# A PSUM bank for u, later signs of rounded weights, and a barrier without the transfers of w2

**Profile.** How to read it: one execution, slowest core, us unless ns; L and a number is a source line. 1 busy time by engine, 2 the same in 40 slices (tenths; PEclk the granted TensorE clock), 3 DMA queues, 4 the chain that set the end, 5 groups by cost and what they waited for, 6 DMA issues and landing times.

```text
span 1375.8 us, 18801 instructions; the slowest of 8 cores (1363.1 to 1375.8 us)
## 1 busy us (share of the span) xinstructions
PE 1185.7 (86%) x6171; PEld 610.2 (44%) x6188; DVE 1105.2 (80%) x2303; ACT 815.8 (59%) x1093; POOL 461.4 (34%) x696
## 2 busy tenths in 40 slices
PE   0476888876357889999999999999999999999897
PEld 0354665655122334444444444444444444444342
DVE  1277888886647899999999999999999999888741
ACT  1777665666368866656666666665666666555201
POOL 2134555554435202222332233322332223221333
PEclk9988777789567789999999999999999999999999
DMA  9997788884665010211121111211112100110020
GB/s 203 332 328 253 220 262 259 256 266 162 184 191 190 20 57 16 77 62 47 46 77 47 62 47 46 77 62 46 46 47 77 62 31 31 47 47 31 31 92 32
DMA packets 42116, 153.86 MB, mean 112 GB/s; under 512 B 5028, under 2 KB 5028, under 8 KB 41764
## 3 DMA queue, kind: packets, MB, share of 16 engines
q1 hardware_dynamic: 41588, 150.03, 34.1%
q0 software_dynamic: 432, 2.62, 1.2%
HBM read 121.70 MB, written 33.55 MB: 113 GB/s over the span
## 4 chain that ended last, share of the span: by engine, by line
PE 68%; DVE 13%; ACT 6%; DMA 5%; POOL 4%; issue 3%; SPq 0%; POOLq 0%; ACTq 0%; DVEq 0%
PE pF L768 32%; PE pO L641 28%; DMA stg<-w1T 3%; PE pF L307 2%; POOL kw L486 2%; PE pF L299 2%; PE pF L325 1%; DVE hsc L355 1%; DVE xs L392 1%; DMA xs<-x 1%; PE pO L371 1%; ACT w2q L488 1%; ACT junk L496 1%; PE pF L873 1%; DVE sm L379 1%
## 5 line engine op out<-in xcount | busy, mean ns | idle before, releaser
L641 PE MATMUL pO<-xqT,w1q 128*128 128x512 bf16 x2048 | 502.2, 392 | 17.7 <-ACT hp L647 17.7
L768 PE MATMUL pF<-w2q,h 128*128 128x512 fp8e4 x2048 | 480.2, 380 | 1.1 <-DVE h L757 1.1
L641 PEld LDWEIGHTS pO<-xqT,w1q 128*128 128x128 fp8e4 x2048 | 202.2, 100 | 271.4 <-issue 72.8
L768 PEld LDWEIGHTS pF<-w2q,h 128*128 128x128 bf16 x2048 | 200.5, 98 | 241.4 <-issue 5.7
L647 ACT ACTIVATE hp<-pO 128x512 bf16<-128x512 f32 x256 | 152.0, 594 | 246.9 <-PE pO L641 246.5
L678 DVE SCALAR_TENSOR_TENSOR h<-hp,cwt,h 128x512 bf16<-128x512 bf16 x256 | 229.7, 897 | 0.7
L664 ACT ACTIVATE bt<-hp,cwt 128x512 bf16<-128x512 bf16 x256 | 183.9, 718 | 6.3
L690 ACT ACTIVATE h<-h 128x1024 bf16<-128x1024 bf16 x128 | 134.8, 1053 | 52.7 <-DVE h L683 50.7
L815 POOL TENSOR_SCALAR sm<-sm 128x1 f32<-128x1 f32 (+1 forms) x33 | 17.1, 519 | 367.5 <-DVE sm L801 367.5
L683 DVE TENSOR_TENSOR h<-h,bt 128x512 bf16<-128x512 bf16 x256 | 114.6, 448 | 21.1 <-ACT bt L664 7.8
L671 DVE TENSOR_SCALAR h<-hp,cwt,cbt 128x512 bf16<-128x512 bf16 x256 | 105.3, 411 | 18.7 <-ACT hp L647 18.7
(11 more groups left out here) (139 smaller groups left out, 1470.5 us busy)
## 6 DMA issues: line engine op xcount, KB each, us to landing
stg<-w1T SPq DMA_DIRECT2D x64, 512.0 KB, 13.4
xs<-x SPq DMA_DIRECT2D x32, 512.0 KB, 8.8
stg<-w2T SPq DMA_DIRECT2D x32, 512.0 KB, 7.3
x2c<-xs SPq DMA_DIRECT2D x32, 512.0 KB, 7.6
stgC<-w2T SPq DMA_DIRECT2D x32, 512.0 KB, 7.1
x2r<-x2c SPq DMA_DIRECT2D x31, 512.0 KB, 4.1
out<-yev SPq DMA_DIRECT2D x31, 512.0 KB, 2.9
x2q<-x2c SPq DMA_DIRECT2D x28, 512.0 KB, 3.3
```

What stands on the lines that cost most here:

```text
L641: p_w1[n] = P(lambda e, k=k: e.matmul(bankW1[n % 2], w1q[:, HD * k + 128 * c:HD * k + 128 * (c + 1)], xT[:, :, k, :], start=(k == 0), stop ...
L768: p_w2[m] = P(lambda e, c=c, jj=jj: e.matmul(pb[:, 512 * jj:512 * (jj + 1)], h43[:, ring(32 * f + c), 128 * g:128 * (g + 1)], w2q[:, D * c ...
```

**Starting point.**

| what | before |
|---|---|
| median of 3 runs | 1373.8 us (1373.44 to 1418.46) |
| profiled execution: its own time | 1377.3 us |
| its span on the slowest core (core 4) | 1375.8 us; all cores 1363.1 to 1375.8 us |
| TensorE busy with matmuls | 1185.7 us, 86% of the span |
| VectorE (DVE) busy | 1105.2 us, 80% |
| ScalarE (ACT) busy | 815.8 us, 59% |
| GpSimd (POOL) busy | 461.4 us, 34% |
| chain that ended last, by engine | PE 68%, DVE 13%, ACT 6%, DMA 5%, POOL 4% |

**Computes.**

```python
# per sequence: x is (4096, 1024); layernorms have no weights
xn = layernorm(x)
u  = xn @ W_in.T                                   # 256 states
a_raw, b_raw, c_raw, d_raw = split(silu(xn @ W_sel_in.T) @ W_sel_out.T, 4)
a, b, c, dg = sigmoid(a_raw), tanh(b_raw), tanh(c_raw), sigmoid(d_raw)
h_t = a_t * h_{t-1} + b_t * u_t                    # scan over the tokens
x   = x + layernorm((c * h + d_param * dg * u) @ W_out.T)

# FFN: activations rounded to 8 bits per token, weights to -1, 0, 1 times mean(|w|)
h   = act_quant(layernorm(x)) @ weight_quant(w1).T # 4096 hidden units
h   = silu(depthwise_conv1d(h, conv_w, 3 taps) + conv_b)
out = x + layernorm(act_quant(h) @ weight_quant(w2).T)
```

**Modification.** The projection u gets the PSUM tensor `pT1`; before, it shared columns 1024 to 1535 of `pF` with the pre-activations of a. The second half of the gates waits for the evacuation of a and d of the pair before, where it waited for that of u. The transposes of the first four quantized groups move to `pT0`, and their evacuation is emitted ahead of u's matmuls. The sign of a rounded weight is emitted at the next call of the generator. Three sums of w2 come ahead of the first rounding of w1. A mean is begun in one step and ended in the next. Weight work is called in steps `H` up to 34 alone (98 pieces in all by the code, 109 before). The barrier leaves out the semaphores of the transfers into `stgC`, of which `kqA` now is the fourth buffer. `meanS` and its constants are computed in phase one.

```diff
-    kqA = sb("kqA", D, F32)
+    kqA = stgC[3]
...
         def ln1_T(gi):
-            q.wait("t", v_idb, a_xn[gi], v_t1[gi - 1] if gi else None)
+            q.wait("t", v_idb, a_xn[gi], pT0_free[0])
...
         def usel_mm(b):
             xT = xinT[b % 2]
-            q.wait("t", v_t1[2 * b + 1], d_win, a_ad[b - 1] if b else None)
+            q.wait("t", v_t1[2 * b + 1], d_win, pT1_free[0])
             for n in range(2):
                 for k in range(8):
                     p_u[b] = P(lambda e, n=n, k=k: e.matmul(
-                        pF[:, 1024 + 256 * n:1024 + 256 * (n + 1)],
+                        pT1[:, 256 * n:256 * (n + 1)],
...
         def u_ev(b):
-            a_u[b] = A(lambda e: e.activation(u_sb[b % 2][:, :], pF[:, 1024:1536], AF.Identity),
-                       v_du[b - 2] if b >= 2 else None, p_u[b])
+            pT1_free[0] = a_u[b] = A(lambda e: e.activation(u_sb[b % 2][:, :], pT1[:, :], AF.Identity),
+                                     v_du[b - 2] if b >= 2 else None, p_u[b])
...
             p_bc[b] = quad(0, (2, 3, 4, 5))
-            q.wait("t", a_u[b])
+            q.wait("t", a_ad[b - 1] if b else None)
             p_ad[b] = quad(1024, (0, 1, 6, 7))
...
-        order = ([(0, p) for p in range(32)] + [(h, p) for p in range(32) for h in (1, 2)]
-                 + [(3, p) for p in range(32)])
-        landed = {}
+        order = ([(0, p) for p in range(32)] + [(2, p) for p in range(3)]
+                 + [t_ for p in range(29) for t_ in ((1, p), (2, p + 3))]
+                 + [(1, p) for p in range(29, 32)] + [(3, p) for p in range(32)])
+        landed, p_mean = {}, []
...
-                                  wk_free.get(k - 8 if k < 96 else k - 4 if k >= 100 else None))
+                                  wk_free.get(k - 8 if k < 96 else k - 4 if k >= 100 else None),
+                                  v_xq[3] if k == 99 else None)
...
-        def rounded(k, dst, src, scale, *toks):
-            kf = kw[k % 2]
-            wk_free[k] = G(lambda e: e.tensor_scalar(kf[:, :], src[:, :], scale, rcc,
-                                                     OP.mult, OP.add), kw_free[k % 2], landed[k], *toks)
-            kw_free[k % 2] = A(lambda e: e.activation(dst, kf[:, :], AF.Sign, bias=nrc,
-                                                      saturate=False), wk_free[k])
-            return kw_free[k % 2]
+        n_kw = [0]
+        late = []
+
+        def rounded(k, dst, src, scale, put, *toks):
+            r = n_kw[0] % 2
+            n_kw[0] += 1
+            kf = kw[r]
+            wk_free[k] = t = G(lambda e: e.tensor_scalar(kf[:, :], src[:, :], scale, rcc,
+                                                         OP.mult, OP.add),
+                               kw_free[r], landed[k], *toks)
+
+            def sign():
+                kw_free[r] = A(lambda e: e.activation(dst, kf[:, :], AF.Sign, bias=nrc,
+                                                      saturate=False), t)
+                put(kw_free[r])
+            late.append(sign)
...
         def weight_work():
...
                 S_ = stage(k)[0]
+                while late:
+                    late.pop(0)()
...
         for H in range(NG + 7):
...
+            if p_mean and len(p_mean) - 1 not in v_mean:
+                mean_end(len(p_mean) - 1)
...
             if gq is not None:
-                quant_T(gq, xqmA)
+                quant_T(gq, xqmA, pT0b, pT0_free)
+                quant_Tev(gq, xqT0[:, D * gq:D * (gq + 1)], pT0b, pT0_free)
...
-            next(work, None)
+            if H < NG + 3:
+                next(work, None)
...
-            if gq is not None:
-                quant_Tev(gq, xqT0[:, D * gq:D * (gq + 1)])
...
-            next(work, None)
+            if H < NG + 3:
+                next(work, None)
...
-            if H < 8 or H % 2:
+            if H < 8 or H % 2 and H < NG:
                 next(work, None)
+            if H == NG + 2:
+                mean_late()
 
         for en in ("sy", "v", "a", "g", "t"):
-            q.wait(en, *q.all())
+            q.wait(en, *[t for t in q.all() if t[0][:2] != "wc"])
```

More of the change, by code:

```diff
@@ L116, in build_program @@
     consts = sb("consts", 8, F32)
-    wsum = sb("wsum", 36, F32)
+    wsum = sb("wsum", 128, F32)
     nmean = sb("nmean", NG + 2, F32)
@@ L121, in build_program @@
     xqT0 = sb("xqT0", 4096, BF16)
+    shift = sb("shift", 128, F32)
+    wrap = sb("wrap", 128, F32)
     both_end = place[0]
@@ L168, in build_program @@
     hxq = sb("hxq", 32, BF16)
-    shift = sb("shift", 128, F32)
-    wrap = sb("wrap", 128, F32)
     yev = [sb("yev%d" % k, D, F32) for k in range(2)]
@@ L219, in build_program @@
         q.wait("g", g_idf)
+        g_sh = G(lambda e: e.affine_select(shift[:, :], ones[:, :], [[1, 128]], OP.is_equal, 0.0,
+                                           base=-1, channel_multiplier=-1))
+        g_wr = G(lambda e: e.affine_select(wrap[:, :], ones[:, :], [[1, 128]], OP.is_equal, 0.0,
+                                           base=127, channel_multiplier=-1))
         v_idb = V(lambda e: e.tensor_copy(identb[:, :], identf[:, :]), g_idf)
@@ L236, in build_program @@
         v_mx, a_sq, g_r3, v_a1, a_k, v_xq, p_t2, a_t2 = Z(), Z(), Z(), Z(), Z(), Z(), Z(), Z()
-        pT1_free = [None]
+        pT0_free, pT1_free = [None], [None]
         a_junk = [None]
@@ L290, in ln1_Tev @@
             dst = xinT[b % 2].ap().rearrange("p (k t) -> p k t", k=8)[:, :, 128 * s:128 * (s + 1)]
-            v_t1[gi] = V(lambda e: e.tensor_copy(dst, pT0b[:, :, :]),
+            pT0_free[0] = v_t1[gi] = V(lambda e: e.tensor_copy(dst, pT0b[:, :, :]),
                          p_sel[b - 2] if b >= 2 else None, p_t1[gi])
@@ L436, in quant_x, with quant_T, quant_Tev @@
                          p_t2[gi - 1] if gi else None, a_k[gi])
-        def quant_T(gi, xqm):
-            q.wait("t", v_xq[gi], pT1_free[0])
+        def quant_T(gi, xqm, bank, free):
+            q.wait("t", v_xq[gi], free[0])
             for c in range(8):
                 p_t2[gi] = P(lambda e, c=c: e.transpose(
-                    pT1b[:, c, :], xqm[:, 128 * c:128 * (c + 1)], identb[:, :]),
+                    bank[:, c, :], xqm[:, 128 * c:128 * (c + 1)], identb[:, :]),
                     inc=(c == 7))
-        def quant_Tev(gi, dst, *toks):
-            pT1_free[0] = a_t2[gi] = A(lambda e: e.activation(
-                dst.rearrange("p (k t) -> p k t", k=8), pT1b[:, :, :], AF.Identity),
+        def quant_Tev(gi, dst, bank, free, *toks):
+            free[0] = a_t2[gi] = A(lambda e: e.activation(
+                dst.rearrange("p (k t) -> p k t", k=8), bank[:, :, :], AF.Identity),
                 p_t2[gi], *toks)
@@ L483, in rounded, with mean_begin @@
-        def rounded(k, dst, src, scale, *toks):
-            kf = kw[k % 2]
-            wk_free[k] = G(lambda e: e.tensor_scalar(kf[:, :], src[:, :], scale, rcc,
-                                                     OP.mult, OP.add), kw_free[k % 2], landed[k], *toks)
-            kw_free[k % 2] = A(lambda e: e.activation(dst, kf[:, :], AF.Sign, bias=nrc,
-                                                      saturate=False), wk_free[k])
-            return kw_free[k % 2]
+        def mean_begin(parts, k):
+            at = 64 * k
+            t = V(lambda e: e.reduce_sum(wsum[:, at + 32:at + 33], wsum[:, at:at + 32], AX), *parts)
+            p_mean.append(P(lambda e: e.matmul(pT0[:, 0:1], ones[:, :], wsum[:, at + 32:at + 33],
+                                               start=True, stop=True), t, pT0_free[0]))
@@ new lines, in mean_end @@
+        def mean_end(k):
+            pT0_free[0] = t = V(lambda e: e.tensor_scalar(
+                wcons[:, 2 * k:2 * k + 1], pT0[:, 0:1], 1.0 / (D * HD), 1e-5, OP.mult, OP.max),
+                p_mean[k])
+            v_mean[k] = V(lambda e: e.reciprocal(wcons[:, 2 * k + 1:2 * k + 2],
+                                                 wcons[:, 2 * k:2 * k + 1]), t)
+            if k == 0:
+                v_mean["cw"] = V(lambda e: e.tensor_scalar(
+                    cwt[:, :], cwt[:, :], wcons[:, 0:1], None, OP.mult), d_small[1], v_mean[0])
@@ L500, in build_program @@
         kw_free = [None, None]
+        kw_free = [None, None]
         def weight_work():
-            sums, rk = [], 0
+            sums = []
             for k, (h, p) in enumerate(order):
@@ L506, in weight_work, with mean_late @@
                 S_ = stage(k)[0]
+                while late:
+                    late.pop(0)()
                 if h in (0, 2):
[L508 to L511, removed]
+                    wk_free[k] = abs_sum(wsum[:, 64 * (h // 2) + p:64 * (h // 2) + p + 1], S_, False,
+                                         landed[k])
+                    sums.append(wk_free[k])
                 elif h == 1:
-                    v_w1q[p] = rounded(k, w1q[:, D * p:D * (p + 1)], S_, wcons[:, 1:2], v_mean[0])
-                else:
```

(28 more changed lines are left out.)

**After the run.** The edit saved 0.55% of the run time.

| what | before | after |
|---|---|---|
| median | 1374.4 us (5 runs) | 1367.5 us (5 runs) |
| ratio | | 0.9945, 95% interval 0.9919 to 0.9972 |
| profiled execution: its own time / span | 1377.3 / 1375.8 us | 1367.5 / 1365.9 us (core 3) |
| DVE busy / POOL busy, page of the slowest core | 1105.2 / 461.4 us | 1118.4 / 474.0 us |
| start of phase one's last residual (`xs`), median of 8 cores | 369.2 us | 374.8 us |

A forecast was written before the change was run, and what follows sets the result against it. TensorE is full behind the second phase's first 38 steps, so when that phase gets there counts. Minus 20, minus 8, minus 11 and plus 3 make minus 36 us, taken as 35: 1339 us, range 1322 to 1358.

The forecast's parts named there:

- The steady part of phase one: First phase: a bank of its own for u and late signs save 1.6 us a pair, 12 to 13 pairs, minus 20 us.
- the chain: Phase one: GpSimd's rounding, the sign behind it on ScalarE, tanh of a and d, then u's 16 matmuls, 3.57 us.
- VectorE as next limit: Phase one: VectorE, busy 33.7 of 40 us, is a next limit, so not all of the waiting can go.
- the other limit: Phase one: the DMA engines, busy 0.89, are a next limit, so not all of the waiting can go.
- The tail: End of phase one, 330 to 380 us, every engine under 53% busy: weight work leaves the last steps, minus 8 us.
- The barrier: Between the phases: GpSimd stands 5.60 us on a transfer of w2, the last x2 store long issued; minus 11 us.
- The ramp of phase two: Early phase two: 30 roundings of w2 instead of 19, about 13 us of sign at most, partly in gaps; plus 3 us.

**Why the prediction was wrong.**

The time fell by 0.55% (ratio 0.9945; the medians are 1374.4 and 1367.5 us), where 1339 us was forecast, with 1322 to 1358 as the range. **The main cause: freeing u took a wait of 1.27 us a pair off VectorE, but it also ran TensorE's work ahead into one stretch and left it idle for 3 to 5 us in front of the output matmuls, which then ran at the lower clock (0.50) while VectorE waited 0.86 us more a pair for them; and VectorE's own operations, beside GpSimd's, got 0.84 us longer. So the steady part of phase one gave nothing, and what is left is what the barrier and the tail gave.** Running u's matmuls three times in the changed kernel, useless work that fills this pause, brought the granted clock to 1.00 on six of the eight cores, a pair of groups there from 17.64 to at most 16.49 us, phase one's last residual from 374.8 to 355.8 us (medians of the cores) and the time to 1349.4 us. That is 0.6 us a pair under the kernel before, not the 1.6 of the forecast: the longer operations stay.

- *The steady part of phase one, forecast minus 20 us.* This is the step that failed: that a bank of its own for u and late signs, by removing waits ahead of u, would save 1.6 us a pair. (The pair was taken as about 20 us; in the trace of before it is 17.0 to 17.9.) The removed wait was real: VectorE's idle time for the transposed input fell from 1.27 us per pair to none. But 0.86 us came back as waiting for the output matmuls, 0.20 as waiting for a and d, and 0.84 as longer operations of VectorE: 17.05 became 17.64 us. The bank by itself, put into the kernel before, made it longer: 1379.6 against 1371.7 us, ratio 1.0065 (1.0043 to 1.0087). Where the rounding of w1 was left out, so that nothing collided, the bank alone took a pair from 15.06 to about 15.9 us and the clock from 1.00 to 0.93.
- *What the forecast named as the chain.* It was right that GpSimd's rounding and the sign behind it held phase one back: left out of the kernel before, a pair took 15.06 us. It was wrong that u's wait for the tanh of a and d was the piece to remove. In every second pair that wait had split TensorE's idle time into 1.48 and 2.03 us, with the clock at 1.00 behind both. In the others the kernel before had a long pause too, 3.16 us ahead of the transposes, and paid for it at the lower clock: the 3.57 us that the forecast read for u's 16 matmuls are that, they took 1.91 us at 1.00. What the change moved is the place: now the slow stretch lies on the output matmuls, and in nearly every pair.
- *VectorE as next limit.* Named, but as a bound at its old length. With the late signs its product of c and h took 1.36 us in the mean (1.02 before) and its y operations 0.63 (0.48), because GpSimd's centering and rounding now ran beside them in nearly every pair. With the signs at once these were 1.10 and 0.48, with the pause filled 1.34 and 0.48; without the rounding the product took 0.69. The DMA engines, named as the other limit, were not one: without the rounding the kernel before ran at 15.06 us a pair with them busy 0.96.
- *The tail, forecast minus 8 us.* From the 26th residual to the last it took 375.15 - 322.38 = 52.8 us before and 374.62 - 327.37 = 47.3 after, on the slowest cores: minus 5.5. The mechanism was right, the size a little large.
- *The barrier, forecast minus 11 us.* Near in size, minus 9.4 us in the middle of the cores, and in part by luck. The wait on the transfers alone was not it: with only the barrier's line changed the way to the first FFN matmul shrank by 2.4 us and the time not measurably (0.9995, 0.9986 to 1.0005). The barrier then ended with the last store of x2. The forecast had that store long issued; it was issued 2.9 us behind the last residual's start and landed 6.8 to 8.3 us later, among the transfers that the last steps' weight work still asked for. With that work moved away it was issued 1.4 us behind and landed after 2.7 to 3.6 us. The 5.60 us on the slowest core was typical (4.54 to 7.00 us on all eight, each ended by a transfer of w2).
- *The ramp of phase two, forecast plus 3 us.* Measured plus 0.5. ScalarE's gaps took in eleven more signs, and only thanks to the late signs: with the signs at once the ramp took 123.4 us instead of 116.5, and the kernel 1377.5 us.

The sum of what was measured, between medians of the cores: plus 5.7 for phase one (its tail included), minus 9.4 for the barrier, plus 0.5 for the ramp, minus 3.2 us in all, beside 6.9 us between the timed medians. Another 2.6 us lie in the rest of the FFN (845.5 to 842.9 us), but the profiled execution of before took 1377.3 us, 2.9 over its median, and four runs of the kernel before (with the barrier's line changed, with the bank for u, without the rounding, and with both of these) show 842.9 to 843.4 us there, so at most 0.5 of these are the change's. Some of the 6.9 us may lie between sets of executions: in three other sets the median of the kernel before was 1371.7, 1375.2 and 1372.0 us. That GpSimd's share and the clock's share of the lost gain add up is not shown; the two were separated only by leaving the rounding out and by filling the pause.

**What to carry to other kernels.**

A wait that is taken off one engine moves that engine's idle time to another place; look at where it comes together, and at what stands right behind it. For TensorE one long pause in front of work that another engine waits for can cost more than two short ones: without the rounding, pauses of 1.34 and 1.75 us went with a clock of 1.00 and 15.06 us a pair, and one pause of 3.2 to 3.4 us, which the bank for u made of them, with 0.93 and about 15.9 us. And a low clock costs by where it falls, so read the granted clock in stretches of a few microseconds and not as a mean: it was 0.90 before, with the slow stretch on the transposes and u of every second pair, and 0.89 after, with it on the output matmuls of nearly every pair. And a barrier ends with its last wait: taking away one of several gave 2.4 us of 9.4.

**What the runs showed of the hardware.**

- More work made it faster: 32 more matmuls per pair, the pause filled, and the kernel went from 1367.5 to 1349.4 us (ratio to before 0.9945 and 0.9866).
- Beside GpSimd's operations on 128x1024, VectorE's product of c and h (two inputs in SBUF) took 1.34 us instead of 0.69. In the changed kernel on core 4, though, b times u, also with two inputs in SBUF, took 0.68 to 0.69 us while GpSimd's centering ran, and there it was GpSimd that took 2.12 us instead of 1.20 (the operations of VectorE behind b times u ran beside it too). The Trainium skill, "GPSIMD Engine Reference", 1. Specifications, says that GpSimd shares its interfaces to SBUF with VectorE and contends with VectorE's instructions of two SBUF inputs; these numbers agree that they contend; either side got slower.
